# A transformer layer: software-pipelining the first layer norm, and moving the V copies ahead of the softmax reciprocal

## The edit

In stage A the body of the tile loop is split into a first part (load, statistics, normalise) and a second part (transposes, copy), and the first part of tile n+1 is listed ahead of the second part of tile n. In stage C the two copies of the next head's V stand ahead of the reciprocal and the multiply on VectorE's list, and no longer behind them.

```diff
-    for tc in range(NTC):
+    def a_stage1(tc):
         slot = tc % 2
         if tc >= 2:
             w("y", vXA, tc - 1)
...
             AF.Identity, bias=stat(par, 7), scale=stat(par, RS)), (vXA, 1))
+
+    def a_stage2(tc):
+        slot = tc % 2
         if tc == 0:
             w("t", dM, 64)
         w("t", vXA, tc + 1)
...
             Pv(0, [(128, 16), (1, 128)])), (vA, 1))
+
+    a_stage1(0)
+    for tc in range(1, NTC):
+        a_stage1(tc)
+        a_stage2(tc - 1)
+    a_stage2(NTC - 1)
...
         if h + 1 < H:
             emit_vt(h + 1)
+            emit_vt_copies(h + 1)
         w("v", tRB, h + 1)
         if h >= 1:
             w("v", vO, h)
...
             Fv(T1, [(1, 1024)]), ALU.mult), (vO, 1))
-        if h + 1 < H:
-            emit_vt_copies(h + 1)
```

## The computation

```python
def _layernorm(x, axis=-1, eps=1e-5):
    m = jnp.mean(x, axis=axis, keepdims=True)
    v = jnp.var(x, axis=axis, keepdims=True)
    return (x - m) / jnp.sqrt(v + eps)

# attention: x (4, 2048, 2048), 16 heads of 128
q = (x @ w_q.T).reshape(B, S, H, Hd)    # k, v in the same way
scores = jnp.einsum('bqhd,bkhd->bhqk', q, k) * scale
p = jax.nn.softmax(scores, axis=-1)
o = jnp.einsum('bhqk,bkhd->bqhd', p, v).reshape(B, S, D)
attn = o @ w_o.T

# ffn: hidden size 8192
ffn = (silu(x @ w_gate.T) * (x @ w_up.T)) @ w_down.T

# the layer
x = x + _layernorm(attn(_layernorm(x)))
x = x + _layernorm(ffn(_layernorm(x)))
```

## Baseline

| what | value |
|---|---|
| time, median of 2 runs | 2942.98 us (2942.25 to 2943.72) |
| the profiled execution: its time | 2937.65 us |
| the profiled execution: span of the slowest core | 2936.1 us |
| TensorE matmul busy | 2346.6 us, 80% |
| VectorE busy | 649.6 us, 22% |
| ScalarE busy | 565.3 us, 19% |
| 0 to 176 us (stage A): TensorE / VectorE / ScalarE busy | 27.98 / 81.37 / 67.49 us |
| 382 to 1305 us (heads of stage C): TensorE / VectorE / ScalarE busy | 669.44 / 312.35 / 319.71 us |
| same stretch: granted TensorE clock | 0.92 of full |

### Profiler output for the unedited kernel

How to read it: one execution, slowest core, us unless ns; L and a number is a source line. 1 busy time by engine, 2 the same in 40 slices (tenths; PEclk the granted TensorE clock), 3 DMA queues, 4 the chain that set the end, 5 groups by cost and what they waited for, 6 DMA issues and landing times.

```text
span 2936.1 us, 26543 instructions; the slowest of 8 cores (2926.4 to 2936.1 us)
## 1 busy us (share of the span) xinstructions
PE 2346.6 (80%) x10704; PEld 1056.6 (36%) x10912; DVE 649.6 (22%) x672; ACT 565.3 (19%) x621; POOL 158.3 (5%) x269
## 2 busy tenths in 40 slices
PE   1159876777777777768679999999999999999960
PEld 1124332333333333323344444444444444444420
DVE  4520124333323333336630000000000000000022
ACT  3321333333333333322200000000000000000011
POOL 0000000000000000000000000000000001111100
PEclk9999999999899999979889999999999999999985
DMA  4234201000101000062344444444444445445579
GB/s 122 100 83 75 36 15 22 15 15 15 22 15 22 15 15 15 8 115 86 101 79 73 78 77 75 79 74 77 79 73 79 77 67 76 72 71 76 72 118 154
DMA packets 67622, 186.33 MB, mean 63 GB/s; under 512 B 4912, under 2 KB 37680, under 8 KB 62256
## 3 DMA queue, kind: packets, MB, share of 16 engines
q0 software_dynamic: 64048, 159.47, 32.9%
q1 hardware_dynamic: 3456, 25.17, 2.7%
HBM read 302.12 MB, written 25.17 MB: 111 GB/s over the span
## 4 chain that ended last, share of the span: by engine, by line
PE 71%; DVE 10%; issue 6%; ACT 6%; DMA 4%; another core or an unknown queue 2%; ACTq 0%; DVEq 0%; POOL 0%; POOLq 0%
PE ps L335 16%; PE ps L629 15%; PE ps L641 15%; PE ps L688 14%; PE ps L427 4%; PE ps L290 4%; DVE afp L499 4%; ACT abf L414 3%; PE ps L405 2%; DVE afp L192 2%; DMA x2s<-afp 2%; DMA out<-afp 1%; ACT abf L244 1%; ACT abf L352 1%
## 5 line engine op out<-in xcount | busy, mean ns | idle before, releaser
L335 PE MATMUL ps<-abf 128*128 128x512 bf16 x2001 | 465.0, 388 | 3.7 <-ACT abf L297 1.3
L688 PE MATMUL ps<-abf 128*128 128x512 bf16 x2007 | 444.2, 381 | 16.9 <-DVE abf L700 8.2
L629 PE MATMUL ps<-abf 128*128 128x512 bf16 x2007 | 451.3, 380 | 5.4 <-DVE abf L609 3.3
L641 PE MATMUL ps<-abf 128*128 128x512 bf16 x2007 | 449.8, 379 | 2.2
L414 ACT ACTIVATE abf<-ps,afp 128x1024 bf16<-128x1024 f32 x256 | 272.8, 1111 | 316.5 <-PE ps L405 169.8
L405 PE MATMUL ps<-abf 128*128 128x512 bf16 x496 | 151.3, 405 | 208.9 <-DVE abf L377 133.5
L335 PEld LDWEIGHTS ps<-abf 128*128 128x128 bf16 x2048 | 205.3, 100 | 260.3 <-issue 31.6
L688 PEld LDWEIGHTS ps<-abf 128*128 128x128 bf16 x2048 | 200.4, 98 | 260.7 <-issue 23.2
L629 PEld LDWEIGHTS ps<-abf 128*128 128x128 bf16 x2048 | 200.9, 98 | 245.6 <-issue 5.3
L641 PEld LDWEIGHTS ps<-abf 128*128 128x128 bf16 x2048 | 200.2, 98 | 241.8
L657 DVE TENSOR_TENSOR abf<-afp,ps 128x1024 bf16<-128x1024 f32 x64 | 78.2, 1222 | 809.2 <-PE ps L641 809.2
(11 more groups left out here) (63 smaller groups left out, 978.5 us busy)
## 6 DMA issues: line engine op xcount, KB each, us to landing
abf<-wg POOLq DMA_DIRECT2D x64, 512.0 KB, 5.1
abf<-wu POOLq DMA_DIRECT2D x64, 512.0 KB, 5.1
abf<-wd POOLq DMA_DIRECT2D x64, 512.0 KB, 5.5
afp<-xb SPq DMA_DIRECT2D x24, 1024.0 KB, 6.2
abf<-wq POOLq DMA_DIRECT2D x16, 512.0 KB, 5.7
abf<-wk POOLq DMA_DIRECT2D x16, 512.0 KB, 5.6
abf<-wv POOLq DMA_DIRECT2D x16, 512.0 KB, 5.3
abf<-wo POOLq DMA_DIRECT2D x4, 2048.0 KB, 35.0
```

Source lines behind the costliest of these rows:

```text
L335: op("t", lambda e, slot=slot, kc=kc, g=g, bank=bank: e.matmul(Pv(bank * 512, [(1, 512)]), Bv(W3 + slot * 2048 + kc * 128, [(1, 128)]), Bv ...
L629: op("t", lambda e, slot=slot_g, kc=kc, half=half, gb=gb: e.matmul(Pv(gb * 512 + half * 512, [(1, 512)]), Bv(W3 + slot * 2048 + kc * 128, ...
L641: op("t", lambda e, slot=slot_u, kc=kc, half=half, ub=ub: e.matmul(Pv(ub * 512 + half * 512, [(1, 512)]), Bv(W3 + slot * 2048 + kc * 128, ...
L688: op("t", lambda e, hc=hc, qc=qc, i=i, base=base, j=j: e.matmul(Pv(qc * 512, [(1, 512)]), Bv(GMAP[hc] + qc * 128, [(1, 128)]), Bv(base + i ...
```

## A guess before measuring

Two places were taken as bounded by chains through VectorE, not by TensorE's rate. Stage A's 60 us and attention's 17 us make 77 us off 2943, so 2866 us, range 2850 to 2888.

## On the chip

New time over old: 0.9764, so faster.

The time went from 2944.85 us (median of 10 runs) to 2877.23 us (median of 11): a ratio of 0.9764, 95% interval 0.9753 to 0.9776, so 2.4% faster.

What follows compares the result with a forecast made beforehand.

Steps and rivals of the forecast that it cites:

- Stage A runs as a closed loop, and its period becomes VectorE's own work: Stage A, sixteen row tiles: VectorE does the next tile's sum and statistics in its 4.47 us gap; period 10.77 to 6.45 us.
- I take 60 of 65 us, for late loads: Stage A: 4.3 us less for each of fifteen tiles, 65 us, lowered to 60 for loads that land late.
- the tight spot: Stage A's loads: a load takes 6.2 us and arrives at about 47.4, where the tile's sum wants it at 47.76.
- In attention most of the wait only moves, behind two score tiles: Head boundaries, TensorE waiting 8.82 us: scores go at once, but the next K projection still waits for the reciprocal.
- That saves about 1 us at each of fourteen boundaries: Attention's head boundaries: saves the multiply and the scores' own time less a copy, about 1 us for each of fourteen.
- About 4 us at the last boundary: Attention's last head boundary, which has no K projection behind it: about 4 us saved.
- The sum, 77 us: Whole kernel: 60 us from stage A plus 17 us from attention, off 2943 us.

## Review

### Why the prediction was right, and where a term was wrong

The main cause of the gain is the reordered first layer norm. With that half of the change alone the kernel took 2880.9 us, with both halves 2874.9 us, where it had taken 2944.0 us (medians of the executions compared); with the V copies moved alone the ratio to the kernel before was 0.9981 (0.9946 to 1.0017), no change that can be told from noise.

*Stage A runs as a closed loop, and its period becomes VectorE's own work.* Right. The forecast was 6.45 us in place of 10.77 us; the period became 6.21 us, without idle time in front of VectorE's copy. The forecast let the copy follow the start of ScalarE's normalise, 4.24 us after the start of the sum; it needn't wait for that, and starts 4.01 us after the sum. The first Q matmul of core 0 starts 66.6 us earlier (185.76 to 119.17 us).

*I take 60 of 65 us, for late loads.* Too cautious by some 6 us. The loads had been read as the tight spot, wanted only about 0.4 us after they would land. But the 6.2 us that was taken for a load is the median of all 24 loads of the input, on core 4; the sixteen loads of this stage took 5.3 us there (5.0 us on core 0), and they took 5.4 us (4.9 us) with the tiles in closer order. VectorE's sum waited for data only twice, 2.4 us in all.

*In attention most of the wait only moves, behind two score tiles.* Right. Before, TensorE waited 8.4 us at a boundary of core 0 for the V copies (the forecast's 8.82 us is from core 4, whose trace lacks one of the score matmuls there); after, it waits 1.10 and 0.54 us for the copies and 5.87 us for the reciprocal. Putting a short copy in the reciprocal's place took that last wait to 0.54 us and the kernel to 2754.7 us, so the reciprocal holds the boundary.

*That saves about 1 us at each of fourteen boundaries.* This is the step that failed. (With the 4 us for the last boundary it makes 18 us, which the forecast puts down as 17.) It is true of the waiting: TensorE's idle time over the fourteen periods fell by 14.7 us (221.4 to 206.7 us). But the step took a wait that is shorter by 1 us for a period that is shorter by 1 us, and took the matmuls behind it at the durations they had. The same matmuls took 17.4 us longer on core 0 (652.96 to 670.35 us), and the periods summed to 877.0 us where they had summed to 874.3 us. Two places make up the difference.

The first is the boundary. The idle time that remains is still long enough for the granted clock to fall to half, and what stands behind it is now the first sixteen matmuls of the K projection: 5.2 to 6.5 us for a group that takes 3.62 us at the full clock, where four score matmuls and part of this group had been slow before. So the 14.7 us less of waiting shortened the boundaries by 7.4 us only (228.3 to 220.9 us on core 0). That the idle time is the cause was shown by filling it: with 24 repeated score matmuls in each of these gaps the group took 3.61 us at every boundary, the clock stayed at 1.00 at the one that was read, the periods summed to 847 us on every core, and the kernel took 2845 to 2846 us, some 30 us less than the full change.

The second is late in the period. The last round of the product with V stands behind a 2.0 us wait for the exponentials, which the change did not touch, and in some heads the clock falls to half there: in 3 or 4 of fourteen before, in 9 or 10 after. This added 10.1 us on core 0 (267.0 to 277.1 us), more than the boundaries had kept. With the V copies moved alone it was 9 to 11 heads, with stage A alone 4 to 7, so the number rose with the V copies moved; but it differs between cores that run the same order. Filling the gaps at the boundary did not lower it (10 heads), and a short copy in the reciprocal's place did (5 or 6). Each of these is from one execution. Why the clock falls behind this wait in one head and not in the next stays open.

*About 4 us at the last boundary.* Right: 3.4 us between the last boundary and the output projection on core 0 (51.89 to 48.48 us). It is about all that attention gave: less the 2.7 us that the other periods lost, 0.7 us on core 0, and the two halves together are some 6 us below stage A alone.

The sum, 77 us, stands against 68 to 69 us measured: 6 or 7 us more from stage A, some 11 to 16 less from attention, and on core 0 a loss of 5.8 us in later stages that no run explains. That the total came out within 9 us is in part luck: the forecast for stage A was too low and that for attention too high, and the two errors partly cancel.

### What to carry to other kernels

In a loop in which two engines pass one tile back and forth, take the period from the idle time in front of the busier engine and list the next tile's independent part there; the period then falls to that engine's own work, if the loads land within two periods. When an operation is moved ahead of another on an in-order engine, ask at once who waits for the one pushed back. And a wait that is shortened but still lets TensorE's clock fall is worth less than its length (here 7.4 of 14.7 us): look at the granted clock of the matmuls behind it, and either remove the wait whole or put work into it. Look at the other waits of the period as well: a short one that was not changed cost more matmul time after the change than before.

### What the runs showed of the hardware

More matmuls made the kernel faster: 336 redundant ones a core, each of them with no use but to keep TensorE occupied, took some 30 us off. And loads that followed each other more closely landed no later: on core 0, at a mean of 166 GB/s over the first 119 us where it was 109 GB/s over the first 187 us, the median landing time of the sixteen loads of stage A was 4.9 us, where it was 5.0 us. The same wait of 2.0 us, at the same place of the program, was followed by matmuls at a granted clock of 0.53 in one head and 1.00 in another.
